# Layer norm of the first stage divided between ScalarE and GpSimd, in a transformer block on eight cores

**Profile.** One profiled execution on the slowest core, in us unless ns is written; L12 is line 12 of the kernel. 1 busy time (PEld: TensorE's weight loads), 2 busy tenths in 40 slices (PEclk: granted clock), 3 DMA queues, 4 the chain that ended last, 5 costly groups with the idle time before them and its releaser, 6 DMA issues.

```text
span 3155.6 us, 91227 instructions; the slowest of 8 cores (3099.1 to 3155.6 us)
## 1 busy us (share of the span) xinstructions
PE 2896.5 (92%) x38146; PEld 1803.0 (57%) x38146; DVE 655.0 (21%) x1127; ACT 2094.2 (66%) x2290; POOL 766.2 (24%) x657
## 2 busy tenths in 40 slices
PE   3666899899999999999999999899999999999998
PEld 2333455455555545555555555444577777777786
DVE  4344421111111111111111111044521111111111
ACT  1455699899999999999999999999611111111111
POOL 6788300001000000010000000122433333333332
PEclk9888999999999999999999999999999999999999
DMA  6445444765765766666656555312356665466461
GB/s 178 132 161 171 141 183 122 140 145 128 163 149 135 159 152 144 144 145 152 135 135 147 122 137 120 134 50 77 128 130 167 142 185 140 94 189 163 82 175 16
DMA packets 136393, 434.86 MB, mean 138 GB/s; under 512 B 77056, under 2 KB 77264, under 8 KB 103744
## 3 DMA queue, kind: packets, MB, share of 16 engines
q0 software_dynamic: 67888, 264.64, 36.7%
q1 hardware_dynamic: 68112, 164.38, 17.5%
HBM read 852.55 MB, written 169.66 MB: 324 GB/s over the span
## 4 chain that ended last, share of the span: by engine, by line
PE 75%; ACT 8%; DMA 5%; issue 4%; POOL 4%; DVE 3%; DVEq 0%; POOLq 0%; ACTq 0%; SPq 0%
PE psB L853 19%; PE psA L835 18%; PE psA L973 15%; ACT pt L1025 8%; PE psK L773 6%; PE psV L782 6%; PE psB L1006 4%; DMA ringd<-wsc,widx 3%; POOL xnb L554 2%; PE psK L1006 2%; PE psV L1006 2%; PE psK L777 2%; DMA ringu<-wsc,widx 1%; POOL ctxb L554 1%; PE psV L769 1%
## 5 line engine op out<-in xcount | busy, mean ns | idle before, releaser
L1025 ACT ACTIVATE pt<-psA 128x1024 bf16<-128x1024 f32 x2048 | 1930.6, 1048 | 132.1 <-PE psA L835 111.7
L853 PEld LDWEIGHTS psB<-vx,pt 128*128 128x128 bf16 x16384 | 616.9, 98 | 497.9 <-issue 497.6
L853 PE MATMUL psB<-vx,pt 128*128 128x65 bf16 x16384 | 864.8, 196 | 25.5 <-DVE cx L1342 12.4
L835 PE MATMUL psA<-qt,kt 64*128 64x512 bf16 x4096 | 806.5, 389 | 31.0 <-ACT pt L1025 29.6
L973 PE MATMUL psA<-xtb,ringu 128*128 128x128 bf16 x9984 | 581.2, 220 | 22.2 <-DMA ringu<-wsc,widx 11.3
L973 PEld LDWEIGHTS psA<-xtb,ringu 128*128 128x128 bf16 x9984 | 569.1, 98 | 44.6 <-issue 28.7
L835 PEld LDWEIGHTS psA<-qt,kt 64*128 64x128 bf16 x4096 | 202.4, 93 | 464.7 <-issue 377.9
L1058 ACT ACTIVATE silb<-psA 128x512 f32<-128x512 f32 x156 | 93.2, 597 | 485.6 <-PE psA L973 480.6
L773 PE MATMUL psK<-xnTs,wqkv 128*128 128x512 bf16 x1024 | 373.0, 399 | 6.4 <-DVE kt L1100 3.9
L782 PE MATMUL psV<-wqkv,xnTs 128*128 128x128 bf16 x3584 | 326.2, 219 | 3.4 <-issue 3.4
L674 POOL DMA_INDIRECT ringu<-wsc,widx x156 | 158.3, 1015 | 341.9 <-PE psA L973 319.0
(11 more groups left out here) (179 smaller groups left out, 1394.6 us busy)
## 6 DMA issues: line engine op xcount, KB each, us to landing
xnTs<-xnT SPq DMA_DIRECT2D x91, 1024.0 KB
wsc<-gate_up POOLq DMA_DIRECT2D x64, 1024.0 KB, 9.7
xst<-x SPq DMA_DIRECT2D x64, 512.0 KB, 4.2
wsc<-down POOLq DMA_DIRECT2D x32, 1024.0 KB, 8.8
xnT<-xnTs SPq DMA_DIRECT2D x16, 1024.0 KB, 6.4
xs<-zero POOLq DMA_DIRECT2D x13, 792.0 KB, 4.2
xre<-x SPq DMA_DIRECT2D x16, 512.0 KB
out<-outst POOLq DMA_DIRECT2D x16, 512.0 KB, 3.2
```

The costliest lines, as they stand in the source:

```text
L835: mm = E.matmul(psA[:, o:o + 512], kt[p % 2][hh * 64:hh * 64 + 64, kc * 128:(kc + 1) * 128], qt_[p % 2][hh * 64:hh * 64 + 64, qb * 512:(qb ...
L853: mm = E.matmul(psB[:, hh * 512 + j * 65:hh * 512 + j * 65 + 65], pt[:, po:po + 128], vx[p % 2][:, vo:vo + 65], start=(group_start(g) and ...
L1025: E.activation(pt[:, (g % 4) * 1024:(g % 4 + 1) * 1024], psA[:, (g % 2) * 1024:(g % 2 + 1) * 1024], AF.Exp, bias=EXP_BIAS, scale=0.125).th ...
```

**Old kernel.**

| | us |
|---|---|
| time, median of 3 | 3148.07 |
| lowest | 3134.93 |
| profiled execution | 3157.11 |
| its span on the slowest core | 3155.6 |
| busy, share of the span: PE | 92% |
| ACT | 66% |
| POOL | 24% |
| DVE | 21% |

**Reference program.**

```python
def _layernorm(x, axis=-1, eps=1e-5):
    m = jnp.mean(x, axis=axis, keepdims=True)
    v = jnp.var(x, axis=axis, keepdims=True)
    return (x - m) / jnp.sqrt(v + eps)
...
    x = L0_attn_x                         # [2, 8192, 1024] f32
    xn = _layernorm(x, axis=-1)
    x = x + _L0_attn_ref(xn, ...) + _L0_ffn_ref(xn, ...)
```

**Patch.** ScalarE normalises, as Identity(x * rstd + nmr) with nmr = -mean * rstd, all tiles of the first two chunks and tiles 0 and 1 of every later one; GpSimd normalises tiles 2 and 3 from the third chunk on, and computes nmr for all of them with two small products more per chunk. The tile 4(c+1) is normalised by ScalarE in slot 7 of chunk c. VectorE copies the transposed tiles 0, 1 and 2 of a chunk, ScalarE tile 3. VectorE takes each tile's statistics two slots earlier. Waits go by who did the work.

```diff
+def on_act(n):
+    return n // 4 < 2 or n % 4 < 2
+def norms_before(n, act):
+    return sum(on_act(i) == act for i in range(n))
+def act_moves(n):
+    return n % 4 == 3
+def moves_before(n, act):
+    return sum(act_moves(i) == act for i in range(n))
...
+        def wait_normalised(E, n):
+            if on_act(n):
+                E.wait_ge(a_nm, norms_before(n + 1, True))
+            else:
+                E.wait_ge(g_nm, norms_before(n + 1, False))
...
 # GpSimd
-                E.wait_ge(g_va, c + 1)
+                mean = mv[:].rearrange("p (n o) -> p n o", o=2)[:, 4 * c:4 * c + 4, 0]
+                E.tensor_tensor(out=mneg[:, 4 * c:4 * c + 4], in0=mean, in1=constv[:, 3:4].to_broadcast([128, 4]),
+                                op=ALU.mult).then_inc(g_va, 1)
+                E.wait_ge(g_va, 2 * c + 2)
                 E.tensor_tensor(out=rstd[:, 4 * c:4 * c + 4], in0=vare1[:, 4 * c:4 * c + 4],
                                 in1=constv[:, 2:3].to_broadcast([128, 4]), op=ALU.pow).then_inc(g_rs, 1)
                 E.wait_ge(g_rs, c + 1)
+                E.tensor_tensor(out=nmr[:, 4 * c:4 * c + 4], in0=mneg[:, 4 * c:4 * c + 4],
+                                in1=rstd[:, 4 * c:4 * c + 4], op=ALU.mult).then_inc(g_nr, 1)
                 for n in range(4 * c, 4 * c + 4):
-                    normalise(n)
+                    if not on_act(n):
+                        normalise(n)
...
 # TensorE
             def transpose_tile(n):
-                E.wait_ge(g_nm, n + 1)
+                wait_normalised(E, n)
                 if n >= 1:
-                    E.wait_ge(a_ev, (n + 1) // 2)
-                    E.wait_ge(v_ev, n // 2)
+                    wait_moved(E, n - 1)
...
 # ScalarE
+            def normalise(n):
+                if n % 4 == 0:
+                    E.wait_ge(g_nr, n // 4 + 1)
+                if n - 3 >= TQ:
+                    E.wait_ge(t_tr, n - 2)
+                E.activation(xn_tile(n), xslot(n), AF.Identity, bias=nmr[:, n:n + 1],
+                             scale=rstd[:, n:n + 1]).then_inc(a_nm, 1)
...
+            for n in range(4):
+                normalise(n)
             for c in range(NCH + 1):
                 for s in range(SLOTS):
                     if step_of(c, s) is not None:
                         exponential(step_of(c, s))
-                    if c < NCH and s % 4 == 0:
+                    if c < NCH and s % 2 == 0 and act_moves(4 * c + s // 2):
                         evacuate_tile(4 * c + s // 2)
+                    if c and c < NCH and s % 2 == 0 and s < 6 and on_act(4 * c + s // 2 + 1):
+                        normalise(4 * c + s // 2 + 1)
+                    if c + 1 < NCH and s == SLOTS - 1:
+                        normalise(4 * (c + 1))
...
 # VectorE
-            for n in range(4):
+            for n in range(5):
                 tile_stats(n)
                 tile_moments(n)
...
-                    if c < NCH and s % 4 == 2:
+                    if c < NCH and s % 2 == 0 and not act_moves(4 * c + s // 2):
                         evacuate_tile(4 * c + s // 2)
...
-                    if c + 1 < NCH and s % 2 == 0:
-                        tile_stats(4 * (c + 1) + s // 2)
-                        tile_moments(4 * (c + 1) + s // 2)
+                    if s % 2 == 0 and 4 * (c + 1) + s // 2 + 1 < NT:
+                        tile_stats(4 * (c + 1) + s // 2 + 1)
+                        tile_moments(4 * (c + 1) + s // 2 + 1)
```

More of the change, by code:

```diff
@@ L281, in build_program @@
         rstd = sb("rstd", NT, F32)
-        nmr = sb("nmr", TQ, F32)
+        nmr = sb("nmr", NT, F32)
+        mneg = sb("mneg", NT, F32)
         mv2 = sb("mv2", 4, F32)
@@ L413, in build_program @@
         g_nm = sem("g_nm")
+        g_nr = sem("g_nr")
+        a_nm = sem("a_nm")
         g_xb = sem("g_xb")
@@ L422, in build_program @@
         v_ag = sem("v_ag")
-        v_nr = sem("v_nr")
         v_ev = sem("v_ev")
@@ L474, in piece, with wait_moved, wait_chunk @@
             return ringd[:, (pc - 4) * 8 * D:(pc - 3) * 8 * D]
+        def wait_normalised(E, n):
[3 more added lines that the diff above has]
+                E.wait_ge(g_nm, norms_before(n + 1, False))
+        def wait_moved(E, n):
+            if act_moves(n):
+                E.wait_ge(a_ev, moves_before(n + 1, True))
+            else:
+                E.wait_ge(v_ev, moves_before(n + 1, False))
+        def wait_chunk(E, c):
+            E.wait_ge(a_ev, moves_before(4 * c + 4, True))
+            E.wait_ge(v_ev, moves_before(4 * c + 4, False))
         def prog_sync(E):
@@ L478, in load_tile @@
                 if n >= NX:
-                    E.wait_ge(g_nm, n - NX + 1)
+                    wait_normalised(E, n - NX)
                 E.dma_start(out=xslot(n), in_=d_x[n * 128:(n + 1) * 128, :]).then_inc(d_xl[n % NX], 16)
             def store_chunk(c):
-                E.wait_ge(a_ev, 2 * c + 2)
-                E.wait_ge(v_ev, 2 * c + 2)
+                wait_chunk(E, c)
                 E.dma_start(out=d_xnT[c], in_=chunk(c)).then_inc(d_st[c % 3], 16)
@@ L585, in next_weights @@
                 load_weights(p + 2)
-            E.wait_ge(g_nm, NT)
+            wait_normalised(E, TQ - 1)
+            wait_normalised(E, TQ - 3)
             E.dma_start(out=d_xno.rearrange("(t p) d -> p t d", p=128),
@@ L789, in first_unit @@
                     if i == 0:
-                        E.wait_ge(a_ev, 2 * m + 2)
-                        E.wait_ge(v_ev, 2 * m + 2)
+                        wait_chunk(E, m)
                         if m:
@@ L940, in prog_tensor @@
             E.wait_ge(d_rc_, 64)
-            E.wait_ge(a_ev, NT // 2)
-            E.wait_ge(v_ev, NT // 2)
+            wait_moved(E, NT - 1)
             E.matmul(psV[:, 0:128], tri[:, 0:128], maskb[:], start=True, stop=False)
@@ L1014, in evacuate_tile @@
                 E.wait_ge(t_tr, n + 1)
-                if n % 4 == 0 and m >= 3:
+                if m >= 3:
                     E.wait_ge(d_st[m % 3], 16 * (m // 3))
@@ L1059, in silu @@
                              psA[:, (n % 2) * 1024:(n % 2) * 1024 + 512], AF.Silu).then_inc(a_sil, 1)
-            E.wait_ge(v_nr, 1)
             E.wait_ge(t_ca, 2 * 9)
@@ L1112, in evacuate_tile @@
                 E.wait_ge(t_tr, n + 1)
-                if n % 4 == 1 and m >= 3:
+                if n % 4 == 0 and m >= 3:
                     E.wait_ge(d_st[m % 3], 16 * (m // 3))
@@ L1317, in prog_vector @@
             E.memset(constv[:, 1:2], 1e-3)
+            E.memset(constv[:, 3:4], -1.0)
             E.memset(constv[:, 2:3], -0.5).then_inc(v_cst, 1)
@@ L1450, in prog_vector @@
                     route_logits()
-            E.wait_ge(g_nm, NT)
+            wait_normalised(E, NT - 1)
+            wait_normalised(E, NT - 3)
             E.memset(vx[1][:].rearrange("p (k o) -> p k o", o=65)[:, :, 64:65], 1.0)
[L1453 to L1456, removed]
             for g in range(PREP_AT, NSTEP):
```

**Outcome.** The kernel now needs 2.9% less time.

The changed kernel takes 3060.81 us (median of 4) beside 3163.36 us before (median of 4). Its ratio to the kernel before is 0.9707 (95% interval 0.9617 to 0.9798): 2.9% or about 92 us faster, with an interval from about 64 to 121 us.

A forecast was written before the change was run, and what follows sets the result against it. GpSimd was taken to pace the first stage; chunks of about 20 us would fall to 14, thirteen saving 78 us and the first three 18: 96 off 3148 gives 3052 us, range 3022 to 3090.

The forecast's parts named there:

- The total: Whole kernel: 96 us off 3148, giving 3052 us, range 3022 to 3090; faster by over 2% given 0.82.
- GpSimd sets the pace: First stage, about 345 us: TensorE waits for GpSimd's normalised tile; two normalisations, 7.6 us per chunk, come off GpSimd.
- The engine sums: Busy time per chunk after the change: GpSimd about 9.1 us, ScalarE 11.7, VectorE 9.7, TensorE at full clock 11.1.
- TensorE with ScalarE set the pace: First stage after the change: three engines come to 10 to 12 us per chunk, and these two set the pace.
- The length of a chunk: First stage: chunks go from about 20 us to 14; thirteen with attention steps save 6 us each, 78 us.
- The first three: First three chunks, without exponentials: held then by the loads and VectorE's statistics, saving about 6 us each, 18 us.
- untouched: Rest of the kernel behind the first stage: only shifted, so nearly all of the stage's saving reaches the end.
- The copy: First stage, per chunk: ScalarE loses one copy of 1.02 us and VectorE gains one of 0.69, reaching 9.7 us.
- allowance of a few us for the hand-overs: First stage, per chunk: hand-overs in fixed order cost a few us over engine sums of 10 to 12, giving 14.
- The way to the other side: First stage: ScalarE's normalisation waits for GpSimd's statistics or a transposition, exponentials stall; about 3165 us; within 2% given 0.14.
- the lesser form: Milder case of that ScalarE stall in the first stage: chunks of 17 us, kernel near 3100 us; no separate chance.

**Why the prediction was right, and where its steps were not.**

**The main cause.** The chunks of the kernel before were paced by a ring, and GpSimd's own work lay not far below it. The ring is this: the deviation of a chunk waits for the statistics of its last tile, VectorE takes these behind its copies of the transposed tiles of the chunk before, and those transpositions wait for their own normalisation and deviation. Once round it took 20.1 us, while GpSimd worked 16.3 us per chunk and stood 3.75 for the statistics. The change shortens the ring twice, as ScalarE normalises the first tile in 1.24 us where GpSimd took 3.78, and as the statistics are taken one tile earlier; and it takes GpSimd's work down to 9.1 us. Neither half gives the whole. With the earlier statistics alone the ring falls below GpSimd's work, and this is then the floor (busy 16.26 of 16.64 us). With all but the earlier statistics the ring itself takes 16.9 us, though GpSimd works only 9.1. The kernels beside each other:

| kernel | chunk, us | last transposition, us | ratio to before |
|---|---|---|---|
| before | 20.1 | 344.3 | 1 |
| earlier statistics alone | 16.6 | 291.2 | 0.987 |
| all but the earlier statistics | 16.9 | 294.4 | 0.989 |
| whole change | 14.6 to 15.0 | 258.8 | 0.971 |
| whole change, copies as before | 13.5 | 241.3 | 0.969 |

(The last transposition is that of the slowest core; the ratio of the whole change was 0.975 when it was timed beside the kernel of the last line.) Of the stage's 86 us, in the mean of the eight cores, the earlier statistics alone bring 51 and the rest of the change adds 35; in the other order it is 51 and 35 as well.

The change did not remove the ring. In a chunk of 15.0 us the chain of waits still leads from one deviation (182.07 us) over ScalarE's normalisation, two transpositions and VectorE's copies, statistics and sum to the next (197.04), and the last seven deviations all lie on it; in a second execution, on another chip, five of the last seven do. Only with the copies two and two again is no deviation on the chain from 90 to 240 us; what sets the 13.5 us there stays open.

**The total.** 3052 us was forecast, 96 us less than before; 3060.81 was measured, and the ratio makes it about 92 us less. The direction and the range of 3022 to 3090 held. That the sum came so close was in part luck: 51 of the stage's 86 us are already reached by a part of the change that the forecast gave no price.

**GpSimd sets the pace.** Half right. TensorE did wait for GpSimd's tile, 73.4 us in 18 waits, and that wait is gone. But a busy time of 16.3 us does not make a chunk of 20.1. The difference of 3.8 us, in which GpSimd stood for the statistics (45.0 us in 12 waits), was not followed up; the prediction took 206.48 us in the chain for the statistics, where it is the next deviation, and it never priced the earlier statistics. With them put back to their old slots, a chunk took 16.9 us although GpSimd worked only 9.1. This is the step that failed: the whole gain was ascribed to the load taken off GpSimd. How much is taken off matters little. With ScalarE normalising one tile of four instead of two, GpSimd worked 12.86 us, and a chunk took 14.59 us, as with the whole change.

**The engine sums.** GpSimd: 9.1 us forecast and measured. VectorE: 9.7 forecast, 9.6 to 9.7 measured. TensorE at full clock: 11.1 forecast, 11.1 to 11.2 measured at a granted clock of 1.00. ScalarE: 11.7 forecast, 11.1 measured. The sum of durations (11.7 us in this chunk too) is more than the busy time, since neighbours overlap: a normalisation that starts at 184.46 and lasts 1.24 us is followed by an exponential at 185.59, 0.11 us before its end. The Trainium skill ("ScalarE: Activation LUTs", What ACT_TABLE_LOAD costs) puts this overlap at about 93 ns, and the trace agrees.

**TensorE with ScalarE set the pace.** This step missed too. On the chain of the chunk from 182.07 to 197.04 us VectorE's instructions are 6.2 of the 15.0 us, ScalarE's 2.0 and TensorE's 1.5. VectorE, busy only 9.6 us, holds the ring, as it takes the statistics of the next chunk's last tile behind its copies.

**The length of a chunk.** 14 us was forecast; the steady chunks took 14.6 to 15.0, and some of the earlier ones up to 19.8. From the fourth chunk's deviation to the sixteenth's it was 249.4 us before (77.84 to 327.21) and 184.2 after (56.86 to 241.07): 65 us over twelve chunks, 5.4 each, where 6 each (78 for thirteen) were forecast. The first three, from deviation to deviation, went from 62.0 to 40.7 us, 21 us where 18 were forecast. Together they make the 86 us. The about 92 of the whole kernel have an interval from 64 to 121 us, so whether anything was gained behind the stage, which the prediction had called untouched, stays open.

**The copy.** The prediction counted the third copy on VectorE as 0.69 us of load on an idle engine. It was worse than that: with the copies shared two and two as before, and all else of the change, a chunk takes 13.5 us, and the kernel 3038.92 us against 3059.83 on the same chip. With three copies VectorE waits in order for the first tile's transposition (2.60 us in the chunk shown) ahead of the statistics and of the sum that TensorE needs, and TensorE waits for this sum up to 2.0 us a chunk. This part of the change costs time. The forecast of 14 us per chunk thus lies between the 14.6 to 15.0 us of the change and the 13.5 us without its new sharing of the copies; its allowance of a few us for the hand-overs was not worked out, and that it came near is luck.

**The way to the other side.** The prediction feared that a normalisation on ScalarE would stand for GpSimd's statistics with the exponentials behind it. In the whole change no such wait is in the trace from 60 us to the end of the stage. With the statistics put back to their old slots the first half happened: ScalarE's normalisation stood 11.6 us in 8 waits, up to 3.3 us, chunks took 16.9 us and the kernel 3097.14 us, as the lesser form forecast (17 us, near 3100). But what TensorE waited for was the normalised tile; from 60 to 300 us no wait of it for an exponential is in the trace. The earlier statistics are what keeps the wait away.

**What to carry to other kernels.**

Compare the pacing engine's busy time with the length of the period first: if it is clearly shorter (16.3 of 20.1 us here), look for a ring; unloading the engine is then only one of two cures. Follow the chain once around, from a step to the same step of the next period, and price each instruction on it, also those that only sit in the order of an in-order engine ahead of it. A unit moved to an idle engine must be judged by what it makes that engine wait for, and by what stands behind it: here a copy of 0.69 us brought VectorE a wait of 2.60 us, and behind it stood a sum that TensorE waited for.

**What the runs showed of the hardware.**

TensorE's clock goes with the gain. After waits of up to 6.0 us before every chunk its granted clock was 0.83 and the chunk's work took 13.38 us. With the waits no longer than 2.0 us the clock was 1.00 and the same work took 11.1. With the statistics put back to their old slots the longest wait was 3.8 us, the clock 0.80 and the work 13.6 us. The longest wait alone does not order the runs: with the earlier statistics alone it was 4.8 us, and the clock of the chunks shown 0.90.

Within a chunk the clock falls behind the wait and comes back while TensorE works. In the kernel before TensorE did nothing from 186.40 to 191.79 us, and then (us; busy us of PE, PEld, DVE, ACT and POOL; granted clock, DMA share, GB/s):

```profile
194.00:196.00 2.00, 2.00 (x14) 0.67 (x12) 0.76 (x2) 1.17 (x2) 2.00 (x2) 0.50 0.04 14
198.00:200.00 2.00, 1.91 (x27) 0.99 (x23) 1.90 (x5) 1.92 (x2) 2.00 (x2) 1.00 1.05 430
```

TensorE's idle time in a chunk was nearly the same with the statistics in their old slots (16.89 - 13.61 = 3.3 us) as with the whole change (14.60 - 11.11 = 3.5 us), so the 2.3 us between their chunks go, in the records, with time at the lower of the clock's two levels, 1.2 instead of 2.4 GHz. This is a reading of the traces; no run varied the clock alone, and how much of the gain is the clock's is not shown. By the Trainium skill ("TensorE: Matmul & The Clock Gate", What's actually happening) the throttled state is the default and activity releases it, and the trace agrees in so far as the clock fell behind the long waits, came back under work and stayed full where the waits were short.

Identity between exponentials cost ScalarE no table load: the changed kernel has two of 1283 ns in all, as before, one at the start and one at the first SiLU. In the chunks shown the transfers rose from 159 to 217 GB/s with the whole change and to 235 with the copies shared as before (DMA share 0.79), and none of TensorE's listed waits from 60 to 300 us was for a transfer.
